# New merge orders for the four streams of a fused conditioning, attention and feed-forward kernel

**Profile.** The page is one execution under the profiler, slowest core; times in us unless marked ns, Lnnn a source line. Parts: engine busy times, 40 slices in busy tenths (PEclk is TensorE's granted clock), DMA queues, the critical chain, the costliest instruction groups (busy, mean ns, idle before and its releaser), DMA issues.

```text
span 3652.5 us, 58642 instructions
## 1 busy us (share of the span) xinstructions
PE 3551.4 (97%) x20454; PEld 2408.1 (66%) x20454; DVE 2559.2 (70%) x7188; ACT 2281.3 (62%) x5147; POOL 802.6 (22%) x882
## 2 busy tenths in 40 slices
PE   5899999999999999999999999999999999999997
PEld 2566666666666666666666666666666666666665
DVE  3577677677677677677677677677677677677764
ACT  1356656666656666656666656666666666666654
POOL 1122221222221222221222221222222222222211
PEclk6899999999999999999999999999999999999999
DMA  5111111101111101111101111101111101111000
GB/s 149 24 26 23 30 30 30 28 11 23 30 30 30 29 11 21 30 30 30 29 13 20 30 30 30 30 13 19 30 30 30 30 13 19 30 30 25 7 7 9
DMA packets 104722, 99.36 MB, mean 27 GB/s; under 512 B 15304, under 2 KB 103152, under 8 KB 104432
## 3 DMA queue, kind: packets, MB, share of 16 engines
q1 hardware_dynamic: 99104, 85.91, 14.5%
q10 hardware_dynamic: 5328, 9.70, 0.8%
HBM read 35.80 MB, written 8.39 MB: 12 GB/s over the span
## 4 chain that ended last, share of the span: by engine, by line
PE 93%; DVE 3%; ACT 2%; issue 1%; SPq 1%; DMA 0%; POOL 0%; POOLq 0%; ACTq 0%; DVEq 0%
PE ps L1101 15%; PE ps L1001 12%; PE ps L1112 7%; PE ps L1077 6%; PE ps L1048 6%; PE ps L1015 6%; PE ps L1068 6%; PE ps L1057 5%; PE ps L916 4%; PE ps L888 3%; PE ps L906 3%; PE ps L1035 3%; PE ps L869 3%; PE ps L859 3%; PE ps L941 2%; PE ps L1105 1%
## 5 line engine op out<-in xcount | busy, mean ns | idle before, releaser
L1101 PE MATMUL ps<-feed_area,w_s 128*128 128x256 f32 x2560 | 613.8, 383 | 1.9 <-DVE feed_area L1395 1.7
L743 ACT ACTIVATE attn_area<-attn_area,f_nb,inv 128x128 f32<-128x128 f32 (+1 forms) x1024 | 545.3, 536 | 9.1 <-DVE f_nb L1361 7.8
L1101 PEld LDWEIGHTS ps<-feed_area,w_s 128*128 128x128 f32 x2560 | 466.1, 191 | 95.5 <-issue 28.2
L615 POOL TENSOR_TENSOR inv<-ssq_f,minus_half 128x16 f32<-128x16 f32 x128 | 410.6, 3208 | 519.7 <-DVE ssq_f L1333 519.5
L1270 DVE TENSOR_REDUCE c_mx<-ps 128x2 f32<-128x512 f32 x512 | 343.4, 687 | 224.8 <-PE ps L888 224.7
L1357 DVE CUSTOM_DVE_ANT_0 attn_area<-ps,cst 128x128 f32<-128x128 f32 (+1 forms) x1024 | 303.6, 352 | 181.7 <-issue 181.4
L696 ACT ACTIVATE cond_area<-ps 128x512 f32<-128x512 f32 x512 | 304.2, 595 | 165.4 <-PE ps L906 160.6
L734 ACT ACTIVATE attn_area<-ps 128x512 f32<-128x512 f32 x256 | 152.5, 596 | 301.5 <-PE ps L1035 299.6
L1112 PE MATMUL ps<-feed_area,w_s 128*128 128x256 f32 x1280 | 298.6, 380 | 0.3 <-DVE feed_area L1406 0.3
L451 DVE COPY attn_area<-ps 128x384 f32<-128x384 f32 x256 | 141.9, 554 | 215.8 <-PE ps L1057 215.5
L769 ACT ACTIVATE feed_area<-ps,b_s 128x256 f32<-128x256 f32 x320 | 145.6, 473 | 219.4 <-PE ps L1101 217.9
(11 more groups left out here) (158 smaller groups left out, 6644.7 us busy)
## 6 DMA issues: line engine op xcount, KB each, us to landing
cond_area<-cond_area SPq DMA_DIRECT2D x384, 128.0 KB, 4.6
res_rows<-in_x SPq DMA_DIRECT2D x32, 256.0 KB, 2.7
out<-res_rows SPq DMA_DIRECT2D x32, 256.0 KB, 2.1
x_rows<-in_x SPq DMA_DIRECT2D x31, 256.0 KB, 2.8
f_rows<-in_fside_BxSxS SPq DMA_DIRECT2D x31, 256.0 KB, 3.1
wqkv_s<-in_L_ffn_wqkv ACTq DMA_DIRECT2D x2, 1536.0 KB
w_s<-in_L_ffn_w ACTq DMA_DIRECT2D x2, 1364.0 KB
cond_area<-cond_area SPq DMA_DIRECT2D x128, 6.0 KB
```

The lines of the kernel that those rows point to most:

```text
L615: nc.gpsimd.tensor_tensor(inv[:, l, t, :], ssq_f[:, l, t, :], minus_half[:, :], ALU.pow).then_inc(SL[l]["inv_norm"], 1)
L743: nc.scalar.activation(soft[:, h % SOFT, lo:hi], soft[:, h % SOFT, lo:hi], ACT.Exp, bias=f_nb[:, l, q, h:h + 1], scale=inv[:, l, q, h:h + ...
L1101: last = mm(ps[:, N0 + f % 2, c * N:(c + 1) * N], w1_s[:, l, k, lo:lo + P], hn[:, k, :], start=(k == 0), stop=(k == KD - 1))
```

**Timings so far.**

| | before |
|---|---|
| time, median of 3 | 3651.79 us (3648.11 to 3657.01) |
| profiled execution: span | 3652.5 us |
| PE busy | 3551.4 us (97%), 20454 instructions |
| PE weight loads busy | 2408.1 us (66%) |
| DVE busy | 2559.2 us (70%) |
| ACT busy | 2281.3 us (62%) |
| POOL busy | 802.6 us (22%) |
| share of PE in the chain that ended last | 93%, DVE 3%, ACT 2%, issue 1% |

**Computes.**

```python
def _L0_cond_ref(seq1, seq2, seq_len1, Wq, bq, Wk, bk, Wv, bv, Wo, bo, b_prev, b_self):
    q = (seq2 + b_self) @ Wq + bq; k = concat(seq1 + b_prev, seq2 + b_self) @ Wk + bk
    v = concat(seq1, seq2) @ Wv + bv
    score = concat(masked(q @ k_prev.T) * SCALE, (q * k_self).sum(-1) * SCALE)
    weights = softmax(score)
    return (weights[..., :-1] @ v_prev + weights[..., -1:] * v_self) @ Wo + bo

def _layer(x, wqkv, qs, ksc, wo, lg, lb, w1, b1, w2, b2):
    q, k, v = split(shift_token(x) @ wqkv)
    q, k = rotary_xpos(l2norm(q) * qs, l2norm(k) * ksc)
    x = x + local_attention(q, k, v) @ wo          # windows of 128, one window back
    a, g = split((layernorm(shift_token(x)) * lg + lb) @ w1 + b1)
    return x + (a * gelu(g)) @ w2 + b2

x = x + _layer(_layer(_L0_cond_ref(x, fside, itok, ...), layer 0), layer 1)
```

**Patch.** The strings and cuts of all four engines are replaced, in the steady pass and at both edges. The lists of steps, the instructions of each step and their waits are as before.

```diff
 ORDER = dict(
-    PE=((57, 24, 27, 1),
-        "NASRASAASSASSRANRSRSARASNASNARSASSANARAASNAASSSSNASAASSAANRAANARSARARSAARNAAARAANSAARRSASNRASSASANRN"
-        "SSSSNSAANNASSSSNRNARSSSASASANASASAARAASANRASRRARAS"),
-    DVE=((55, 21, 26, 1),
-        "RRRRASAAASSNAASASSSSASARSRANNRRSSSAAAANAASASSSNASSNAASAANAASSRRSAANARRRARRNSAAARRAANAAASAANSASSSAASN"
-        "ASAAAASAAAAAAANAASNNSASSSNSSNSRSRRRNSSSNRSRSNNRSSA"),
-    Activation=((54, 24, 26, 0),
-        "AANANAASASASARSASARSSANNRARARAAAAASSSAANSSSSSNNSSSSAASNARRRAAANARRARSSANSAAAARANAAARSANASAARSSNNAASS"
-        "SRSSNASNSNNNRRASSRSSNNRSAASSASSASAASASAAARASARSRRR"),
-    Pool=((56, 8, 17, 0),
-        "SSSRSRSSSSRRRRRSRNRSSSSRRNNSNANSSSSSNAANASNRAAASSSSRRRRSARANANRRAAAAARAAAAAAAARAAAARNRNNSNSSSSRSSSSS"
-        "SSSSSSSSSNSSSNNAAAASAAAANNANAAAAAAAAAANAAAAAAAAAAA"),
+    PE=((57, 23, 25, 1),
+        "SRASASASARASNSARSASSNRSRRAASANAANSSASANRAAASSNSASASSNASAANAARSSNAARSRRAANRAAASRANASARSSAANNSRSASSASR"
+        "RNSANAASARASSSAANSNSRASAARSNASSANAANASASSARSRARNRA"),
+    DVE=((56, 22, 26, 0),
+        "NAAASSAARRSASAANSRSSSRRAANAASSARNRSSNRAASNSAAASASSSANAAASNASRSASARNNAASARNAASARASANAASSSANSANRSSRASRA"
+        "AASSARNSNAASSSSAAAASNSNRSSNNRARRRNRSSRAASSAAAAASAR"),
+    Activation=((56, 22, 25, 0),
+        "NRARASAASSSARNSAAAASARASSNRRSSNRSNAASNSSSASAARASANSAAAASSSRSNAAAASRAANRARNARNASARANAASSRASSANSNSRASA"
+        "ASAARNNSRSSAARAASSSNSSANSASASRANASAAASSSNARRRANARS"),
+    Pool=((56, 20, 26, 1),
+        "RAAARRSSRSNSANAANSRSSAAARSSANSNSSAASSNNASASARRSSASAAARRNANARANARRSSSSASAAANSAARNASNSSNASRSAANSASSRAA"
+        "ASRSAASSASSSSAASAAARNSSRARARAANAARNSANASRSAAASANRN"),
 )
...
 HEAD = dict(
     PE=(
-        "AAAAAAAAAAAAAAAAAAAAAAAAAAAAAAAAAAAAAAAAAAAAAAAAAAAAAAAAAARARRARARARRAASSAARRRRAAARAAAAASAAAAASSAAAA"
...
+        "AAAAAAAAAAAAAAAAAAAAAAAAAAAAAAAAAAAAAAAAAAAAAAAAAAAAAAAAARRAAARRRAAARSRRAARAARSRAARAASAAASSAAAAAAASA"
...
 TAIL = dict(
     PE=(
-        "NRSNSRSNSRSRNRSSSNNSRSSNNSSSNSSSSSSRSRSRRNRSRNSRSSRRNSNSSNNNRNSSSSRNSSNSSSRSSSSSNSSRRNRSRRNRSSSSNSNS"
...
+        "RSSNSRSNSSRSRRNSSSRSNSSRSSSNSSSSNSSRSRNRRSRSRNSNSRSSNSSRSRSSSNSRSRNSSNNSNSSSSNRNNSNSSNRRNRSRRNSRNSSS"
...
```

More of the change, by code:

```diff
@@ L124 @@
 ORDER = dict(
-    PE=((57, 24, 27, 1),
-        "NASRASAASSASSRANRSRSARASNASNARSASSANARAASNAASSSSNASAASSAANRAANARSARARSAARNAAARAANSAARRSASNRASSASANRN"
-        "SSSSNSAANNASSSSNRNARSSSASASANASASAARAASANRASRRARAS"),
-    DVE=((55, 21, 26, 1),
-        "RRRRASAAASSNAASASSSSASARSRANNRRSSSAAAANAASASSSNASSNAASAANAASSRRSAANARRRARRNSAAARRAANAAASAANSASSSAASN"
-        "ASAAAASAAAAAAANAASNNSASSSNSSNSRSRRRNSSSNRSRSNNRSSA"),
-    Activation=((54, 24, 26, 0),
-        "AANANAASASASARSASARSSANNRARARAAAAASSSAANSSSSSNNSSSSAASNARRRAAANARRARSSANSAAAARANAAARSANASAARSSNNAASS"
-        "SRSSNASNSNNNRRASSRSSNNRSAASSASSASAASASAAARASARSRRR"),
-    Pool=((56, 8, 17, 0),
-        "SSSRSRSSSSRRRRRSRNRSSSSRRNNSNANSSSSSNAANASNRAAASSSSRRRRSARANANRRAAAAARAAAAAAAARAAAARNRNNSNSSSSRSSSSS"
-        "SSSSSSSSSNSSSNNAAAASAAAANNANAAAAAAAAAANAAAAAAAAAAA"),
+    PE=((57, 23, 25, 1),
+        "SRASASASARASNSARSASSNRSRRAASANAANSSASANRAAASSNSASASSNASAANAARSSNAARSRRAANRAAASRANASARSSAANNSRSASSASR"
+        "RNSANAASARASSSAANSNSRASAARSNASSANAANASASSARSRARNRA"),
+    DVE=((56, 22, 26, 0),
+        "NAAASSAARRSASAANSRSSSRRAANAASSARNRSSNRAASNSAAASASSSANAAASNASRSASARNNAASARNAASARASNAASSSANSANRSSRASRA"
+        "AASSARNSNAASSSSAAAASNSNRSSNNRARRRNRSSRAASSAAAAASAR"),
[5 more added lines that the diff above has]
+        "ASRSAASSASSSSAASAAARNSSRARARAANAARNSANASRSAAASANRN"),
 )
@@ L140 @@
     PE=(
-        "AAAAAAAAAAAAAAAAAAAAAAAAAAAAAAAAAAAAAAAAAAAAAAAAAAAAAAAAAARARRARARARRAASSAARRRRAAARAAAAASAAAAASSAAAA"
-        "AAASAASAAASAAAAAAASSSSASAAAASSASSAASAAAASSSASASASANARARARARRNARARAAANRSNNAARANNARANRAAANARAASAASAANA"
-        "AAAAASAARAASRSARSASSARSARSAAASSAASAAASSSARSSSRSSAASSAAARASARARNSRARAS"),
+        "AAAAAAAAAAAAAAAAAAAAAAAAAAAAAAAAAAAAAAAAAAAAAAAAAAAAAAAAARRAAARRRAAARSRRAARAARSRAARAASAAASSAAAAAAASA"
+        "SAASAAAAASASSSAASAAASSAASSAAASAASAAASASAAAASAASASANARAARRRARARNASANSRRARAANRAANAARNAARANASAAANNASSAA"
@@ L144 @@
+        "NAASSAASAAARAASSRSASASAAAASARSAASSRRAASSAAASSAARRASASAASARASRARNRA"),
     DVE=(
-        "SSAAAAAAAAAAAAAAAAAAAAAAAAAAAAAAAAAAAAAAARRAAAAAAAAAAAAAAAAAAAAARAAAARRRRARAARRAAARRRAAAAASAARAAAASA"
-        "AAASASAAAAAAAASSSASSAAAAAAAAASSSSSSASSAAAAASASASAASSASNSAARAANRRAAARRANRARNARNRRRRNAAANNAAAAAAAASAAN"
-        "AAAAANAAAASSASSSSSAAAAASAAASAAAAASSSSSSSSSRSSSSSARRARARAARAAANR"),
+        "AAAAAAAAAAAAARAAAAAAAAAAAAAAAAARAASAAAAAAAAAAAAAAAASAAAAAAAAAARAARAARARARAARRRAAAAAASRAASAAAAASRAASA"
@@ L148 @@
+        "RAASSAASSAAASASAAASASAASAAAAAAAASSAAAAASAARSSSSASASAANAASRSAARARNRARRARANAAANRRRANAAAARNNAASANAASSAA"
+        "NSAAAANSASARSAASSASAAAASSAASAASSAAASASRAASRASASRARRRAASAASRRSASA"),
     Activation=(
-        "AAAAAAAAAAAAAAAAAAAAAAAAAAAAAAAAAAAAAAAAAAAAAAAAAAAAAAAAAARAARAARARRARRAARRAASAASARRAAARAAAAASAAAAAA"
-        "SAAAASSASAAAASAASAAASSSAAASASSASSAASSAASAASAASASAARAAAAARSRRNNRARRARANAANARANNNSNRNNAAAARAAAARAAASAA"
-        "AAAASARAASSSAASRAASASSARARARSSAAAASSSSSASASSSSSRAAAAARRAARRRSSSR"),
+        "AAAAAAAAAAAAAAAAAAAAAAAAAAAAAAAAAAAAAAAAAAAAAAAAAAAAAAAAARRAARARARAAARAAARARASARAAARRRASSAASAASAAAAA"
@@ L152 @@
+        "SAASAAAASASAASSASAASASSSAASAAAASSAAAASASAAAAAASAAARAASRNARRARNARNARRRRSAAANASASNRANRNAAAAANASAAAASAA"
+        "SAAAASASRSSASASARASAAARAANSSSASASAASSSRARAASAARSASASNARAARASARR"),
     Pool=(
-        "AASAAASAAAAASASRSSSSAAAAAASSSSSAAAASSSSAASAASASSSAAARSAAAASSSSASSAAAAAAAAAAASSSAAAAAAAAAAAAAAASSSSSR"
-        "RRSRSSSAAAAAAARAAAAAAAAAAAAAAAAAAAAAARRRRRRAAAAAAAAAARAAAAAAAAAAAAAAANNNNAANNAARRRNRAAAAANNRNRAAAAAA"
-        "AAAAAAAAAAAAAAAAAAAAAAAAAAAAAAAAAAAAAAAAA"),
+        "AAAAAASASARAAASSAAAARAAAASAAAAAAAAAASAAAAAAASAAAASAAAARAAAASRAAASSAAASAAAASRSAAAASAAASRAASAARAASARSA"
@@ L156 @@
+        "AAASASAAASASAARRSASASRASAAAAAAAAAAAAAAAAARRAARNNSANASAARAAAAAAAARASNAARSAAANARAASRAAAAANRSAASSRAASNA"
+        "ASSSAASRAAAAASAAAANASSASSSANSRNAASRRARASSAARARARARAAAAAAAARNARA"),
 )
@@ L159 @@
     PE=(
-        "NRSNSRSNSRSRNRSSSNNSRSSNNSSSNSSSSSSRSRSRRNRSRNSRSSRRNSNSSNNNRNSSSSRNSSNSSSRSSSSSNSSRRNRSRRNRSSSSNSNS"
-        "SNSSSNNSSNNSSSSNSSSSSSSNRNRNRRRNRRSRNRSRRNRSNSSNSSSNSSSSSSNSSSSSSSSNSSNNNNNNNNNNN"),
+        "RSSNSRSNSSRSRRNSSSRSNSSRSSSNSSSSNSSRSRNRRSRSRNSNSRSSNSSRSRSSSNSRSRNSSNNSNSSSSNRNNSNSSNRRNRSRRNSRNSSS"
+        "NNSSSSSNSSSNSSSSNSSSSSNSSNRNRRNRRSRRNRNRSRRNRNSSNSNSSSNSSSSSSNSSSSSSSSNSSNNNNNNNNNNN"),
     DVE=(
-        "RRRRASNSASSNSSSNSRNRSSNNRSSSRNSSSSRSRSSSSSRRRNSNNRNRSSSSNSRNSSRNNSNNSRSSSSNSSSSRSNRSSRRRSSSNRRSNNSRS"
-        "SSSNSSSNSRNNSNSSSNSRSSSSSSSSRSNNNSNRRRRNRNRRNRRNSSSSNNSSSSSSSSSNSSNSSSSNSSSNNNNNNNNNNNR"),
+        "NSNSSSNSSSSRNSARRRRSSSSRSNRRSSSSSRSNSRSRNSRSNSNRNSSSNSSSSRSSRSRSNSNSNSSSNRNNRSRNSRSRSNRNRSNRSRNNSSNS"
+        "SSSSNRNSSSSSSNSSSSSSNSNSSRSSNRNNRNRRSRRNRNRRNSNSSSSNSNSRSRSSSSSSSSSSNSSNNSSNNNNNNNNNNN"),
     Activation=(
-        "ANAANRSSSNRSRNRNSSRNSSNSSRNSSSSNSSSSSNRSSSRRRNSRSRNRSSNNSRRNSSRNNNNNSNSRSSSSSSSSRSSSRSSRSRRNSRNRSSSS"
-        "SSNNSNSSNNNNSSSSSSSSSNSSSSNRNRRRNRRSNSSRRNRRRSRNNSNNSSSSSNSSSSSSSSSSSSSSSSNNNNNNNNNNNN"),
+        "RARNSNSRSSSNRSNSRSSSRRSNSSSSSRSSRSSNSSSRNRRRSSRNSSSRNNNSSSSSSSRNRSNSSNSNRSSRNNSSSNNNRSSRRSRNRNRNSSRN"
+        "SSNSNSSSSSSNSSSSSSNSSSSSNNRNNRNRRRRRNRSNRRSRSSRNNSNNSSNSSSSSSSSSSSSNSSSNSSNNNNNNNNNNNSS"),
     Pool=(
-        "SSASSRRRRRRRNRSSSSSSSSRRRNNNSSSRSRRRRRSSSSRRRRSSSNSSNNSSNRRRNRRRSNNNNRRRRRRNNNNNNSSSSSSSSSNSSRRRRNNR"
-        "RRRRNNNSSSSSSSSSSSNNSSNNNSSSNNNRRRRRRRRNNNNRRNNNNNNNNNSNNSSSNNSSNSSSSSSNNSSSSSSSSSSSSSSSSSSSSSSSSSSS"
-        "SSSSSSSSS"),
+        "SSRSRSSRSRRNNSNRSRRSNSNSSSSRRNRSNSRSSSRRSSSRSSSSSSNSNNSNSSRSRNRRNSSSRNSSNSNSSSNSSSRRNSSSNRNSSNRSNSNS"
+        "SSNNSRNNRRSNNNNRSRRNSRSSNSNASSNSRSRSNRSRSNNSRSSNSSNSSNSSNRSRNSSNSSNSSSNSNNRSNNSNSRSSNSS"),
 )
```

**Estimate beforehand.** The prediction took TensorE to bound the kernel, with only its stalls movable: 3651.8 us less 15 us from the steady passes and 1 us from both edges gave about 3636 us, range 3594 to 3674.

**Effect.** The kernel now needs 1.3% less time.

The kernel took 3605.26 us (median of 4 runs, 3602.86 to 3608.72) against 3650.24 us: a ratio of 0.9872, with a 95% interval of 0.9858 to 0.9886. The profiled execution has a span of 3606.4 us, 46.1 us less than before.

A forecast was written before the change was run, and what follows sets the result against it.

The forecast's parts named there:

- TensorE bounds the kernel and its work stays, only its stalls can move: Steady stretch: TensorE busy 1193.8 of 1200 us, other engines 73% or less; no step, wait or size changes.
- Some stalls do not show as idle time: TensorE's steady pass: most stalls hide in busy time, a wait hidden in the pipeline costing about 0.2 us.
- the 5 to 7 us estimated: The part of a steady pass of about 109.5 us that the order of steps can move.
- 25 to 35 waits of 0.2 us: Estimated breaks in the steady stretch's chain that cost 0.2 us each, out of 137 pieces in 120 us.
- The difference between 1.73 and 1.93 us of the same eight matmuls is a wait hidden in the pipeline: L1101 matmuls at two places: the difference was read as one hidden wait of about 0.2 us.
- The second place that the prediction compared: Four transposes of L1035, taking 0.44 or 0.66 us, also read as a hidden wait of about 0.2 us.
- The letters interleave more evenly, so there is more foreign work between a step and its producer: All four engines' strings: runs of equal letters go and GpSimd's pass agrees with the others; two to three hidden waits fewer.
- 0.5 us a pass, 15 us in all: Steady passes: the gain from fewer hidden waits, 0.5 us times 29 passes, about 15 us.
- Two to three hidden waits fewer: Each steady pass: the expected drop in hidden waits from the new order, taken as 0.5 us.
- 1 us from both edges: Beginning and end, where TensorE idles 40 us in the first 100 and 25 in the last 132: 1 us gained together.
- The strongest way to the other side, four or five waits of 0.2 us more in each pass, 3677 us: New orders disagree among engines at a few places in each of 29 passes: 25 us more; slower had chance 0.28.

The follow-up runs named there:

- the kernel with 51 changes of shape: The kernel after with neighbouring letters of TensorE's steady string exchanged, so a pass has 51 changes of weight shape instead of 40: 3750.65 us.

**Why the prediction was right on the side and the range, and wrong on the mechanism and the size.**

The main cause of the 45 us: the new orders make the steady pass 1.19 us shorter, 34.5 us over 29 passes, with the same streaming time of 102.2 us (the time in which the columns of the matmuls pass through TensorE). Read from the distances between the starts of matmuls, two things give it. Changes of weight shape on TensorE (from a load of 128 by 128 to one of 64 rows, 64 columns or at most 32 columns, or back) cost 0.78 us less a pass: they fell from 44 to 40, and those that lead back to float32 matmuls, where the second one starts late as well, from 12 to 4. Waits hidden between matmuls fell by 0.42 us. The period is measured; the split between the two is worked out from prices, of which one kind was tested by a run of its own. The two edges give the other 11.6 us of the profiled difference of 46.1.

The forecast of a faster kernel, 3636 us in a range of 3594 to 3674, holds partly by luck: by this split the larger share of the gain in a pass comes from something that the prediction did not have.

- *TensorE bounds the kernel and its work stays, only its stalls can move.* Right: 20454 matmuls in both, and 7046 instead of 6956 starts in the same 1200 us.
- *Some stalls do not show as idle time.* Right, and it is why 99.5% busy left room: of a pass of 109.5 us, 7.3 us went beyond streaming, close to the 5 to 7 us estimated. That the sizes agree is luck, as the estimate counted 25 to 35 waits of 0.2 us, while 6.4 of the 7.3 us are changes of shape by the prices. Of the 7.3 us the new orders removed 1.2.
- *The difference between 1.73 and 1.93 us of the same eight matmuls is a wait hidden in the pipeline.* This is the step that failed. It is a change of weight shape: the slow ones followed matmuls with 32 columns of weights, the fast ones followed 128 columns, and the first load of a new shape starts only with its own matmul. With twelve-column loads made 128 wide and no letter, wait or instruction changed, the next matmul started 0.11 to 0.12 us after the start of the pair of transposes instead of 0.20 to 0.21 at three of four places, and the pass went from 108.30 to 108.12 us. The second place that the prediction compared, four transposes in 0.66 us instead of 0.44, was a wait, on ScalarE. The Trainium skill has the rule, in TensorEngine Tiling (Array Packing), section Key Properties: "Mode switching requires drain". The trace agrees, if each change of load shape is taken as such a switch: by start distances a change costs 0.09 to 0.19 us here, and the run with the wider loads shows 0.09 to 0.10 us for the kind that it removed.
- *The letters interleave more evenly, so there is more foreign work between a step and its producer.* The runs of letters were a poor guide. GpSimd's string, which changed most in look, gave nothing in the pass: put back alone, the old string made the pass 0.18 us shorter still, 108.12 us, started the sixth sequence 6.2 us later, and the kernel took 3612.18 us instead of 3605.26. What counts is which step stands between which two: two exchanges of neighbours in TensorE's string, neither moving a step by more than 0.9 us, cost 28 us, nearly all by one wait on ScalarE's exponential. That even letters made the 0.42 us of fewer waits is neither shown nor excluded. The strings of VectorE and ScalarE were not tried apart from TensorE's; their share stays open.
- *0.5 us a pass, 15 us in all.* Mis-sized by more than half: 1.19 us a pass, 34.5 us. Two to three hidden waits fewer would have been 0.4 to 0.6 us, near the 0.42 us measured for waits; the shape changes were not in the sum.
- *1 us from both edges.* Mis-sized: 6.6 us at the beginning and 5.0 us at the end, whose cause was not tried. With GpSimd's old strings alone the sixth sequence started 6.2 us later, so GpSimd's order has a part in the beginning; kernels with one and the same order there differ by up to 4 us, and through which wait it acts stays open. The longest wait for the transfers that place queries and keys (15.3 us before, 10.3 after) does not show it: other kernels with the new strings there had up to 14.1 us, and one with all the old ones 11.1.
- *The strongest way to the other side, four or five waits of 0.2 us more in each pass, 3677 us.* It did not come, and as a danger it was named too small: with TensorE's string of before changed by exchanges of at most 1.8 us, to the same 40 changes of shape, the kernel took 3770.3 us, mostly by new waits of up to 0.9 us in every pass.

**What to carry to other kernels.**

Where TensorE is over 99% busy, take the distance from start to start of its matmuls, subtract the streaming time and sort the rest by what stood ahead: a load with other rows or columns in the array, or a semaphore. When streams are merged, put steps of one weight shape side by side, but only where no step comes ahead of its producer: here a change of shape was worth 0.1 to 0.2 us, and one badly placed step 0.8 us and more in every pass. Behind the return to the full shape, bfloat16 matmuls lost 0.1 us less than float32 ones with 256 columns. Judge an order by its timed pass, not by the look of its letters.

**What the runs showed of the hardware.**

- A weight load of 76 bf16 columns with a stride of 8 elements took 225 ns; 128 contiguous columns took 97 ns, 12 contiguous ones 85 ns.
- ScalarE's new string has 64 more table loads (5211 instructions for 5147), two a sequence, 1.28 us each, 82 us in all, and the kernel is faster all the same, on an engine that is 65% busy. No run leaves them out, so that they cost nothing is not shown; ScalarE's share of the chain that ended last rose from 2% to 10%. The two groups of these loads that grew (busy us, mean ns, idle before), before and then after:

```profile
L769 ACT ACT_TABLE_LOAD x60 | 77.0, 1283 | 1.1
L743 ACT ACT_TABLE_LOAD x32 | 41.1, 1283 | 0.6
```

```profile
L768 ACT ACT_TABLE_LOAD x93 | 119.3, 1283 | 1.7
L742 ACT ACT_TABLE_LOAD x64 | 82.1, 1283 | 1.1
```

- A wait can cost clock as well. In the kernel with 51 changes of shape, TensorE was idle for 1.3 us and soon after for 0.2 us at one place of each pass. In four of the steady passes the clock then fell; in the one shown, 2.48 of 4 us were busy, in the next 4 us the granted clock was 0.62, in part at 1.2 GHz instead of 2.4, and eight L1100 matmuls took 3.37 us instead of 1.73. Stretch, length, busy time, clock, DMA:

```profile
1700.00:1704.00 4.00, 2.48 (x18) 1.00 0.00 0
1704.00:1708.00 4.00, 4.00 (x17) 0.62 0.01 4
1708.00:1712.00 4.00, 4.00 (x30) 0.95 0.02 4
```
